# Cross-attention and int8 FFN on one core: u is turned by transposing DMAs instead of TensorE, and the rows run query by head

**Trace summary.** The page is one execution under the profiler, slowest core; times in us unless marked ns, Lnnn a source line. Parts: engine busy times, 40 slices in busy tenths (PEclk is TensorE's granted clock), DMA queues, the critical chain, the costliest instruction groups (busy, mean ns, idle before and its releaser), DMA issues.

```text
span 329.5 us, 8049 instructions
## 1 busy us (share of the span) xinstructions
PE 308.1 (94%) x2818; PEld 240.7 (73%) x2818; DVE 242.5 (74%) x457; ACT 160.2 (49%) x319; POOL 165.0 (50%) x172
## 2 busy tenths in 40 slices
PE   7399999699999999999899989999899989999995
PEld 6297687478767777768676877687678776778895
DVE  4456978986788676887887687868985879776464
ACT  2148976245554554346544652456345623456510
POOL 4114467565764576445844593457545745442200
PEclk9757999999999999999999999999999999999999
DMA  7510010100010001000010001000000000000000
GB/s 200 153 55 0 3 66 7 70 2 0 3 54 18 4 2 60 12 2 7 10 60 0 0 8 62 0 7 0 0 0 0 0 0 0 0 8 3 2 0 9
DMA packets 3732, 7.30 MB, mean 22 GB/s; under 512 B 232, under 2 KB 2392, under 8 KB 3712
## 3 DMA queue, kind: packets, MB, share of 16 engines
q1 hardware_dynamic: 2288, 5.53, 5.2%
q10 hardware_dynamic: 1424, 1.50, 1.9%
HBM read 6.80 MB, written 0.23 MB: 21 GB/s over the span
## 4 chain that ended last, share of the span: by engine, by line
PE 73%; DVE 14%; issue 6%; DMA 4%; ACT 1%; POOL 0%; SPq 0%; POOLq 0%; DVEq 0%
PE pc L576 14%; PE scores L551 10%; PE scores L552 9%; PE scores L553 9%; PE side L466 9%; PE pc L578 7%; DVE maxes L859 6%; DVE prob_lo L1019 4%; DMA c<-in_ctx 4%; PE side L417 4%; PE side L474 1%; ACT uT_hi L743 1%; PE side L483 1%; DVE uT_lo L893 1%; PE side L495 1%
## 5 line engine op out<-in xcount | busy, mean ns | idle before, releaser
L1128 POOL TENSOR_TENSOR prob_lo<-prob 125x448 f16<-125x448 f32 x118 | 112.8, 964 | 120.6 <-ACT prob L764 120.5
L764 ACT ACTIVATE prob<-scores 125x448 f32<-125x448 f32 x192 | 102.9, 544 | 91.5 <-PE scores L553 88.8
L859 DVE TENSOR_REDUCE maxes<-side 128x1 f32<-128x500 f32 x168 | 110.7, 673 | 12.7 <-PE side L466 8.1
L576 PE MATMUL pc<-cn,prob 125*128 125x193 f16 x672 | 95.7, 247 | 0.0
L578 PE MATMUL pc<-cn,prob_lo 125*128 125x97 f16 x672 | 91.9, 207 | 0.0
L576 PEld LDWEIGHTS pc<-cn,prob 125*128 125x128 bf16 x672 | 65.5, 98 | 8.1 <-issue 2.0
L578 PEld LDWEIGHTS pc<-cn,prob_lo 125*128 125x128 f16 x672 | 65.7, 98 | 7.4
L551 PE MATMUL scores<-g_lo,cT_hi 97*125 (+1 forms) x192 | 69.2, 361 | 0.1
L466 PE MATMUL side<-cT_hi,g_hi 96*128 96x500 f16 x168 | 63.4, 377 | 5.4 <-DVE maxes L859 5.1
L552 PE MATMUL scores<-g_hi,cT_lo 96*125 (+1 forms) x192 | 67.8, 353 | 0.0
L553 PE MATMUL scores<-g_hi,cT_hi 96*125 (+1 forms) x192 | 67.2, 350 | 0.0
(11 more groups left out here) (129 smaller groups left out, 335.5 us busy)
## 6 DMA issues: line engine op xcount, KB each, us to landing
c<-in_ctx SPq DMA_DIRECT2D x8, 562.5 KB
wq<-in_L_xattn_w_q ACTq DMA_DIRECT2D x1, 512.0 KB, 4.6
wo<-in_L_xattn_w_out ACTq DMA_DIRECT2D x1, 512.0 KB, 18.8
wk<-in_L_xattn_w_k ACTq DMA_DIRECT2D x1, 384.0 KB, 6.2
wv<-in_L_xattn_w_v SPq DMA_DIRECT2D x1, 384.0 KB, 13.0
out_y<-y SPq DMA_DIRECT2D x4, 56.0 KB, 1.6
x_in<-in_x SPq DMA_DIRECT2D x1, 168.0 KB, 6.6
rhs_in<-in_L_ffn_rhs SPq DMA_DIRECT2D x1, 64.0 KB, 17.6
```

Of the source, the lines that this page charges most:

```text
L576: pe.matmul(acc, prob_hi[:, j % NPB, rows], cn[:, b2, j, 0:CN], start=(j == 0 and r < 4), stop=False, skip_group_check=True)
L764: act.activation(prob[:, j % NPB, half * HALF:(half + 1) * HALF], scores[0:KP, half, 0:HALF], ACT.Exp).then_inc(exp_done, 1)
L859: dve.tensor_reduce(maxes[:, m // NC, m % NC:m % NC + 1], side[:, k % 2, 0:CW], AX.X, ALU.max).then_inc(side_free[k % 2], 1)
L1128: pool.tensor_tensor(prob_lo[:, j % NPB, cols], prob[:, j % NPB, cols], prob_hi[:, j % NPB, cols], ALU.subtract).then_inc(lo_pool, 1)
```

**Timings so far.**

| | before |
|---|---|
| median time, us | 329.13 |
| span of the profiled execution, us | 329.5 |
| TensorE busy, us (share) | 308.1 (94%) |
| VectorE busy, us (share) | 242.5 (74%) |
| ScalarE busy, us (share) | 160.2 (49%) |
| GpSimd busy, us (share) | 165.0 (50%) |
| chain that ended last: PE, DVE, issue, DMA | 73%, 14%, 6%, 4% |
| L483, transposes of u | 56 matmuls, 8.8 us busy |
| L495 to L497, u times M | 192 matmuls, 33.5 us busy, weight load 130 ns each |
| L743 on ScalarE / L893 on VectorE, the split of turned u | 4.6 + 3.5 + 1.7 + 1.4 us / 5.4 + 3.9 + 1.5 + 1.3 us |

**Task.**

```
# x (8, 56, 128), ctx (8, 1500, 96), 16 heads of 64
def xattn(x, cond, w_q, w_k, w_v, w_out, b_out):
    q = (x @ w_q).reshape(B, SQ, 16, 64)
    k = (cond @ w_k).reshape(B, SKV, 16, 64)
    v = (cond @ w_v).reshape(B, SKV, 16, 64)
    attn = softmax(einsum('bqhd,bkhd->bhqk', q, k) * 64 ** -0.5, axis=-1)
    return einsum('bhqk,bkhd->bqhd', attn, v).reshape(B, SQ, 1024) @ w_out + b_out

def ffn(lhs, rhs):            # both quantised to int8 by their absolute maximum
    ...
    return acc.astype(float32) * lhs_scale * rhs_scale

x = x + xattn(layernorm(x), ctx, w_q, w_k, w_v, w_out, b_out)
x = x + ffn(layernorm(x), ffn_rhs)
```

**Patch.** u is split in place of its transpose: ScalarE makes the high part, GpSimd the low part (VectorE in the tail), both f16 and padded with zeros from 96 to 128 columns, and SyncE turns each with one transposing DMA, two a batch. The two `ut` uses of the side banks, seven TensorE transposes a batch and the copies out of PSUM on ScalarE and VectorE go. SyncE issues the transposes of batch b-4 behind the context load of batch b. The columns of g, and so the rows of u, are ordered by query and then head, so that the product with M reads both batches of a pair as one operand whose columns are 16 elements apart (`head::H`), which before were 112 in a row. Both output products stand at slice 6, and wait there for the turned u of the pair. In the tail 30 filler matmuls stand ahead of the output product, before there were 10 and 5 ahead of the two groups of transposes.

```diff
-TAIL_WARM = {("ut", 0): 10, ("ut", 1): 5, ("ft", 0): 16}
+TAIL_WARM = {("out", 0): 30, ("ft", 0): 16}
-UT = [(4, 0, "ut", 0), (5, 0, "ut", 1)]
-OUT = [(5, 1, "out", 0), (6, 0, "out", 1), (11, 0, "ft", 0), (11, 2, "fm", 0)]
+OUT = [(6, 0, "out", 0), (6, 1, "out", 1), (11, 0, "ft", 0), (11, 2, "fm", 0)]
...
-        uT_hi = sb("uT_hi", [DC, H, 2, Q], F16)
-        uT_lo = sb("uT_lo", [DC, H, 2, Q], F16)
+        u16 = sb("u16", [128, 2, NR, 128], F16)
+        uT = sb("uT", [128, 2, 2 * ROWS], F16)
...
-            return g.rearrange("c (b r) -> c b r", r=ROWS)[:, 2:B, head * Q:(head + 1) * Q]
+            return g.rearrange("c (b q h) -> c b q h", q=Q, h=H)[:, 2:B, :, head]
+        def g_heads(g, s, half):
+            return g[0:DC, rows_of(s, 1, 0, ROWS)].rearrange("c (q h) -> c h q", h=H)[:, half * HG:(half + 1) * HG, :]
...
         def add_parts(eng, s, n):
             eng.wait_ge(u_part_done, s.times(2, -1 + n))
-            at_least(eng, ut_full, s.times(2, -2))
+            at_least(eng, u_lo_done, s.times(1, -1))
...
+        def u_low(eng, s):
+            eng.wait_ge(u_hi_done, s.times(1))
+            eng.tensor_tensor(u16[:, 1, :, 0:DC], u[:, :, :], u16[:, 0, :, 0:DC], ALU.subtract).then_inc(u_lo_done, 1)
...
-            for b in range(2, B):
-                sp.wait_ge(ct_full, NC * (b - 1))
-                sp.wait_ge(c_lo_done, b - 1)
-                sp.dma_start(c32[:, b % 2], c_dram[b]).then_inc(c_loaded[b % 2], 16)
+            for b in range(2, B + 4):
+                if b < B:
+                    sp.wait_ge(ct_full, NC * (b - 1))
+                    sp.wait_ge(c_lo_done, b - 1)
+                    sp.dma_start(c32[:, b % 2], c_dram[b]).then_inc(c_loaded[b % 2], 16)
+                if b >= 4:
+                    of = b - 4
+                    sp.wait_ge(u_lo_done, of + 1)
+                    if of >= 2 and of % 2 == 0:
+                        sp.wait_ge(out_full, of)
+                    rows = slice(of % 2 * ROWS, (of % 2 + 1) * ROWS)
+                    for low in (0, 1):
+                        sp.dma_start_transpose(uT[:, low, rows].rearrange("p (t r) -> p t r", r=128),
+                                               u16[:, low].rearrange("p t c -> p (t c)")).then_inc(uT_loaded, 16)
...
-            def turn_u(s, k, m):
-                bank = side_bank(s, k)
-                pe.wait_ge(u_done, s.times(2, -1 + m))
-                for r in range(4 * m, min(4 * m + 4, NR)):
-                    mm = pe.transpose(bank[0:DC, (r % 4) * 128:(r % 4 + 1) * 128], u[:, r, :], ident[:, :])
-                mm.then_inc(ut_full, 1)
...
             def project_out(s, k, m):
                 bank = side_bank(s, k)
-                ku = use_of(s.schedule, "ut", m)
-                pe.wait_ge(side_free[ku % 2], s.freed(ku + 2))
+                pe.wait_ge(uT_loaded, s.times(32))
                 for h in range(HG):
                     head = m * HG + h
-                    hi = uT_hi[:, head].rearrange("c b q -> c (b q)")
-                    lo = uT_lo[:, head].rearrange("c b q -> c (b q)")
+                    hi, lo = uT[0:DC, 0, head::H], uT[0:DC, 1, head::H]
...
+            def u_high(s):                       # ScalarE, at the end of slice 3
+                act.wait_ge(u_done, s.times(2))
+                act.wait_ge(u16_zeroed, 1)
+                at_least(act, uT_loaded, s.times(32, -32))
+                act.activation(u16[:, 0, :, 0:DC], u[:, :, :], ACT.Copy).then_inc(u_hi_done, 1)
...
                     if j == 3 and s.t0 > 0:      # GpSimd
                         add_parts(pool, s, 0)
                         add_parts(pool, s, 1)
+                        u_low(pool, s)
                     if j == 4 and s.t0 < B - 1:
                         split_c(s)
```

More of the change, by code:

```diff
@@ L112 @@
 FIRST = in_order(RHS, CT, G, M_LATE, MAXES, MROW)
[L113 to L116, removed]
+ODD = in_order(CT, MAXES, MROW)
+EVEN = in_order(OUT, CT, MAXES, MROW)
+LAST = []
+TAIL = [("out", 0, 0, 0), ("out", 1, 0, 0), ("ft", 0, 0, 0), ("fm", 0, 0, 0)]
 assert all(len(s) % 2 == 0 for s in (PREP, FIRST, ODD, EVEN, LAST, TAIL))
@@ L323, in build @@
         max_full, mrow_full = sem("max_full"), sem("mrow_full")
-        ut_full = sem("ut_full")
+        uT_loaded = sem("uT_loaded")
         out_full, ft_full, fm_full = sem("out_full"), sem("ft_full"), sem("fm_full")
@@ L332, in build @@
         c_hi_done = sem("c_hi_done")
-        ut_hi_done = sem("ut_hi_done")
+        u_hi_done, u_lo_done, u16_zeroed = sem("u_hi_done"), sem("u_lo_done"), sem("u16_zeroed")
         lo_pool = sem("lo_pool")
@@ L346, in g_rest, with heads_of @@
         def g_rest(g, head):
-            return g.rearrange("c (b r) -> c b r", r=ROWS)[:, 2:B, head * Q:(head + 1) * Q]
[L350 to L360, removed]
+            return g.rearrange("c (b q h) -> c b q h", q=Q, h=H)[:, 2:B, :, head]
+        def g_heads(g, s, half):
+            return g[0:DC, rows_of(s, 1, 0, ROWS)].rearrange("c (q h) -> c h q", h=H)[:, half * HG:(half + 1) * HG, :]
+        def heads_of(bank):
+            return bank.rearrange("c (h q) -> c h q", q=Q)
         def add_parts(eng, s, n):
             eng.wait_ge(u_part_done, s.times(2, -1 + n))
-            at_least(eng, ut_full, s.times(2, -2))
+            at_least(eng, u_lo_done, s.times(1, -1))
             rows = slice(0, 4) if n == 0 else slice(4, NR)
@@ L395, in _ @@
                     sp.dma_start(out_dram[p], y[:, p, :]).then_inc(out_stored, 16)
-            for p in range(2, NP):
-                sp.wait_ge(y_done, p + 1)
-                sp.dma_start(out_dram[p], y[:, p, :]).then_inc(out_stored, 16)
             sp.wait_ge(out_stored, 16 * NP)
@@ L459, in first_pass @@
                     if s.t0 < 1:
-                        pe.wait_ge(g_hi_done, s.times(2, 3))
+                        pe.wait_ge(g_hi_done, s.times(2, 4))
                     else:
                         pe.wait_ge(grest_copied, H)
-                if m == 3 * NC and s.t0 < 1:
-                    pe.wait_ge(g_hi_done, s.times(2, 4))
                 bank = side_bank(s, k)
@@ L524, in rhs_work @@
                         .then_inc(rhs_full, 1)
-            WORK = {"ct": transpose_c, "g": make_g, "m": make_m, "max": first_pass, "mrow": turn_max, "ut": turn_u,
+            WORK = {"ct": transpose_c, "g": make_g, "m": make_m, "max": first_pass, "mrow": turn_max,
                     "out": project_out, "ft": turn_q, "fm": linear, "rhs": rhs_work}
@@ L714, in g_hi_half @@
                 act.wait_ge(g_full, s.times(2, 2 + half + 1))
-                act.activation(g_hi[:, rows_of(s, 1, half * HALF, HALF)],
-                               side[0:DC, k % 2, 0:HALF], ACT.Copy, scale=G_DOWN).then_inc(g_hi_done, 1)
+                act.activation(g_heads(g_hi, s, half), heads_of(side[0:DC, k % 2, 0:HALF]), ACT.Copy, scale=G_DOWN).then_inc(g_hi_done, 1)
             def g_rest_out(head):
@@ L736, in max_row @@
                                    ACT.Copy).then_inc(side_free[k % 2], 1)
[L738 to L744, removed]
+            def u_high(s):
[3 more added lines that the diff above has]
+                act.activation(u16[:, 0, :, 0:DC], u[:, :, :], ACT.Copy).then_inc(u_hi_done, 1)
             def rhs_out(s, k, m):
@@ L751, in rhs_out @@
                         .then_inc(side_free[k % 2], 1)
-            WORK = {"ct": ct_hi, "g": g_hi_half, "m": m_out, "mrow": max_row, "ut": u_turned, "rhs": rhs_out}
+            WORK = {"ct": ct_hi, "g": g_hi_half, "m": m_out, "mrow": max_row, "rhs": rhs_out}
             def side_work(s, j, place):
@@ L782, in step @@
                         split_c(s)
+                    if j == 3 and s.t0 > 0:
+                        u_high(s)
             def copy_weights(full, to, bank, rows):
@@ L830, in _ @@
             s = Step(B, TAIL)
-            for m in range(2):
-                u_turned(s, m, m)
+            u_high(s)
         @block.vector
@@ L844, in g_lo_half @@
             def g_lo_half(s, k, half):
-                cols = rows_of(s, 1, half * HALF, HALF)
                 dve.wait_ge(g_hi_done, s.times(2, 2 + half + 1))
-                dve.scalar_tensor_tensor(out=g_lo[0:DC, cols], in0=side[0:DC, k % 2, 0:HALF],
-                                         scalar=G_DOWN, in1=g_hi[:, cols], op0=ALU.mult,
+                dve.scalar_tensor_tensor(out=g_heads(g_lo, s, half), in0=heads_of(side[0:DC, k % 2, 0:HALF]),
+                                         scalar=G_DOWN, in1=g_heads(g_hi, s, half), op0=ALU.mult,
                                          op1=ALU.subtract).then_inc(side_free[k % 2], 1)
@@ L888, in take_u @@
                     add_parts(dve, s, 1)
[L890 to L894, removed]
+                    u_low(dve, s)
             def m_low(bank, n):
@@ L1006, in rhs_quantise @@
                     .then_inc(rhs_step, 1)
-            WORK = {"ct": ct_lo, "g": g_lo_half, "ut": u_low, "m": m_lo_half, "max": chunk_max, "mrow": max_row,
```

(2 more changed lines are left out.)

**Estimate beforehand.** TensorE, busy for 94% of the span, was taken to bound the steady steps. From 329 us: minus 9 gain, plus 6 tail, 8 stalls and 2.5 strided weight loads gave about 336.5 us, range 324 to 348.

**Effect.** Run time went up by 27.8%.

The kernel with the change takes 418.72 us, median of four runs (418.29 to 419.01), against 330.86 us before: a ratio of 1.278, 95% interval 1.272 to 1.284. It is 88 us slower. The runs of the kernel before differ from one another by up to 8 us (326.6 to 334.7 us in all sessions), so a difference of a few microseconds between two kernels says little.

The account below looks back on a forecast made before the run.

Parts of the forecast that it names:

- The weight loads: Output product: reading weights with a 16-element gap, 0.03 us more for each of 192 loads, 5 us, half counted.
- its fastest case: Whole kernel: DMAs land within 3 us beside the context load, no stalls, strided loads free, tail costs 3 us; 322 us.
- The clock: Tail: perhaps 1 us more from a lower clock after the idle time.
- The stall behind the context load: Two even steps still loading context: turned u lands near 170, TensorE stalls about 4 us in each, 8 us.
- The gain of 9 us: Overlapped batches: seven transposes leave TensorE, 7.7 us over seven batches; with side-bank hand-overs and VectorE work gone, 9 us.
- VectorE's relief of 1.5 us a batch: Each batch: 1.5 us of VectorE's work goes, counted within the 9 us gain.
- The tail: After u is complete: split 1.4 us and both DMAs 5 us, 6.4 in place of 1.2; 6 us longer with the clock.

**Why the prediction was wrong.**

**The main cause.** The kernel became 88 us slower mainly because of the row order; the DMAs have the smaller part. Ordering rows by query and then head puts a gap of 16 f16 elements, 32 bytes, between neighbours of one head, in everything that writes g or loads the turned u as weights. On its own, with u still turned by TensorE, the kernel took 402.6 us against 331.4 us. With the row order taken back in two parts from the changed kernel, the writes gave back 24.0 us (418.7 to 394.7) and the weight loads 31.1 us (to 363.7). So the row order is worth 55 to 71 us and the DMAs 16 to 32 us, by which of the two is put in or taken out first.

**The writes were missing from the sum.** The prediction priced the reads of u in the new order and put nothing for the writes of g in it, without a reason. The copies of g, 96 by 336 elements with 32-byte steps in what they write, went from 510 to 1647 ns on ScalarE and from 843 to 1672 ns on GpSimd. ScalarE's sixteen alone are 18 us more, all in the preparation, and with the old writes put back the preparation and step 0 took 88.9 us in place of 110.5. This is the first of the two steps that failed most.

**The weight loads were sized at 0.03 us each more, half of it counted, 2.5 us.** (192 loads at 0.03 us are 5.8 us, where the prediction has 5; and its fastest case, 329 - 9 + 3, is 323 us and not 322. Neither slip matters beside the miss.) Measured: 305 ns in place of 130 a load, products 0.21 us apart in place of 0.055, at four places of 48 products: 30 us. Undoing them saved 31.1 us; in the profiled executions the even steps and the tail, where the products stand, became 26.5 us shorter. That is the second. The Trainium skill, page "SBUF — State Buffer", section "Specifications (TRN2)", says that SBUF has lines of 16 bytes and needs at least two hits on a line for full bandwidth. By that rule a step of 32 bytes, one hit a line, pays on each element; the trace agrees for the loads (305 against 130 ns) and shows it for the writes of ScalarE too (1647 against 510 ns). The row of the profile before that could have been taken for a comfort, the bf16 view of the probabilities, which is read with a 4-byte step at the same 98 ns as neighbouring f16, has four hits in such a line and says nothing on 32 bytes.

**The clock.** The prediction allowed 1 us for it in the tail and none in the steps. With the row order alone, and no wait longer than 1.3 us ahead of the products, the granted clock fell from 1.00 to 0.50 in the middle of the products with the gap, while TensorE's record shows no idle time. It had stayed at 1.00 under the same products without the gap. An even step became 11.8 us longer there, and the slower pace of the products accounts for 7.4 of them; the other 4.4 us are put down to the clock, which no run separates. In the tail of the changed kernel the clock is 0.57 where 32 filler matmuls follow the products: they take 5.46 us, before 3.35, and the next transpose waits 1.5 us longer for them, near the 1 us allowed.

**The stall behind the context load.** The mechanism was right: the transposes stand in SyncE's queue behind a load that waits for GpSimd, and TensorE waits for them. The size was off: 4 us a step were forecast, 9.8 us measured, in the same two even steps, and 1.9 us in the third, where none was forecast. The split of c ended 2.8 us later in the step than before and not 1.5 (10.7 against 7.9 us from the start of the step), as GpSimd also waited 0.95 us for ScalarE and its low part of the probabilities took 1.31 us in place of 0.93 ahead of the split; TensorE came for u 9.6 us into the step, not 11.6; and load and transposes took 8.5 us, not 6. With the row order taken back, turning the issue round, so that the transposes go ahead of the load, cut the wait to 1.9 us and the time by 16.9 us.

**The gain of 9 us did not come.** Seven transposes of u did leave TensorE in each batch, 1.1 us, but a step that does nothing else new took 33.21 us, before 33.07. The low part of u, 1.46 us on GpSimd, held one of VectorE's own low parts beside it (1.56 us for an operation of 0.61 us alone) and pushed GpSimd's split of c onto the next (2.44 us, before 1.95 beside the same split), so the row maxima came late and TensorE waited 1.47 us for one, before 0.84. With that low part left out, these two took 1.17 and 1.54 us, the wait 0.45 us and the step 31.93 us, 1.14 us less than before: close to the 1.1 us that the transposes had occupied. In the last step, where GpSimd splits no c, 0.7 us of gain came even with the low part in (23.0 to 22.3 us). The Trainium skill, page "SBUF — State Buffer", section "Terms", describes a port pair that VectorE and GpSimd share, held for a full instruction while the other blocks. The trace agrees: VectorE's held operations end 0.5 us after GpSimd's do. The prediction counted VectorE's relief of 1.5 us a batch and not what the new work on GpSimd would take from it.

**The tail** was forecast 6 us longer. The way from the finished u to the output product is 6.1 us, forecast 6.4; two transposes land there within 4.3 us of the first issue. With the row order taken back and nothing else the tail was 7.4 us longer than before, near the forecast; in the changed kernel it was 13.9 us longer, and the slow weight loads are the other 6.5.

**What is left.** With both uses of the row order taken back, the transposing DMAs alone cost 32 us, and 15 us once they go ahead of the load. That kernel reads two heads of one batch as weights in place of one head of two, so it measures the amount of work and is not a finished kernel. The two costs apart, 71 and 32 us, are 15 us more than the 88 us together. Both bring the lower clock in the same even steps, which may be paid once; this is not shown. What stays open is how much of the preparation's 25 us each of the copies has: two kernels with the same preparation took 88.9 and 81.4 us for it, so single executions tell it only to within some 7 us.

**What to carry to other kernels.**

Before a change of layout, list every instruction that writes or reads the tile and its step in bytes, writers and weight loads included; here a 32-byte step made ScalarE's f16 writes three times and weight loads more than twice as long, and that outweighed all that the change was about. A DMA that the critical engine will wait for goes into its queue ahead of loads that are needed later, above all of one that itself waits. Work moved onto GpSimd can be paid by VectorE where the two overlap, as here, so look at VectorE's durations beside it, not at GpSimd's idle share.

**What the runs showed of the hardware.**

- ScalarE writing f16 with a 32-byte step: 96 by 336 elements in 1647 ns, with neighbours 499 to 510 ns. GpSimd with one such output and one such input: 1672 against 843 ns. VectorE with one such output and one such input, 96 by 448 elements: 2061 against 618 ns.
- Loading 112 f16 columns of weights with a 32-byte step takes 305 ns and lets products start 0.21 us apart at either clock level; with neighbours it is 130 ns and 0.055 us at the full clock, 217 ns and 0.107 us at the half.
- The granted clock fell from 1.00 to 0.50 with TensorE busy without a gap in the records, amid products that slow weight loads held 0.21 us apart; under the same products 0.055 us apart it stayed at 1.00.
- A transposing DMA of 128 by 896 f16 took 1.3 us to issue and landed 3.0 us after its issue began (median) when no load stood ahead of it; behind a 562 KB load, up to 3.8 us to issue and 8.3 us to land.
